# A four-layer cross-attention kernel: when two slots' score maxima, one query split and the keys of layer 1 are made

## What was changed

Three edits. First, the table of quads: before, slot 3 made the maxima of quads 23 to 27 and slot 4 those of 28 to 32, one quad in four steps. After, slot 3 makes 23 to 29, with two quads in each of its third and fourth group of four steps (steps 8 to 15), and slot 4 makes 30 to 32 in its last twelve steps; quads 25 to 29 are all of slot 5. Second, the key hop `K` stands at step 3 rather than step 1 in slots 4 to 7. Third, VectorE's subtraction in the split of the queries that slot 3 projects in its last step (the queries of slot 6) stood at step 0 of slot 4, after that step's `steer` and maxima; it now stands in the tail of slot 3, between the copies of its last five heads.

```diff
-FIRST_QUADS = {-2: [[], [], [0], [1], [2]], -1: [[3], [], [], [], []], 0: [[4, 5], [6, 7], [8, 9], [10], [11, 12]]}
+FIRST_QUADS = {-2: [[], [], [0], [1], [2]], -1: [[3], [], [], [], []], 0: [[4, 5], [6, 7], [8, 9], [10], [11, 12]],
+               3: [[23], [24], [25, 26], [27, 28], [29]], 4: [[], [], [30], [31], [32]]}
...
-    "after text": dict(FULL=[0], PT=[4], K=[1], LATE=[2, 3], SEM=[6], SEMT=[7], V=[11], M=[14], AT=[9], WT=[14], OUT=[16],
+    "after text": dict(FULL=[0], PT=[4], K=[3], LATE=[2, 3], SEM=[6], SEMT=[7], V=[11], M=[14], AT=[9], WT=[14], OUT=[16],
                        EARLY=[17, 18], Q=[18]),
-    "steered": dict(FULL=[0], PT=[4], K=[1], LATE=[4, 4], SEM=[5], SEMT=[6], V=[14, 18], M=[13], AT=[7], OUT=[10],
+    "steered": dict(FULL=[0], PT=[4], K=[3], LATE=[4, 4], SEM=[5], SEMT=[6], V=[14, 18], M=[13], AT=[7], OUT=[10],
                     EARLY=[16, 18], Q=[17]),
...
-                    for key in parts_at(s * H + h):
-                        hop(key)
+                    if s * H + h != B * H:
+                        for key in parts_at(s * H + h):
+                            hop(key)
...
                 if s == B - 1:
                     for h in range(H - 5, H):
                         copy_text(s, h)
+                        if h == H - 4:
+                            for key in parts_at(B * H):
+                                hop(key)
```

## The computation

```python
# layer 1: x (4, 256, 160), context (4, 256, 256) = 77 text rows, then 179 image rows
q = x @ Wq
k_text, v_text = text @ Wk, text @ Wv
logits = einsum('bhqd,bhkd->bhqk', heads(q), heads(k_text)) * scale
text_out = softmax(logits) @ heads(v_text)
scores = einsum('bhqd,bhkd->bhqk', heads(q), heads(ip @ Wk_ip)) * scale
text_probs = softmax(q @ k_text.T * scale)      # over all 160 channels
q_sem = text_probs @ text
sem = einsum('bqc,bnc->bqn', q_sem, ip) * scale
fused = scores + 0.5 * sem[:, None]
ip_probs = softmax(fused) * spatial_mask
x = (text_out + ip_probs @ heads(ip @ Wv_ip)) @ Wout + bout + x
```

## Where the time went without the edit

| | before |
|---|---|
| median of three runs | 639.74 us |
| the profiled execution, its own time | 643.69 us |
| its span in the profile | 641.9 us |
| mean granted TensorE clock | 0.91 |
| TensorE busy | 557.0 us (87%) |
| VectorE busy | 390.3 us (61%) |
| ScalarE busy | 385.7 us (60%) |
| GpSimd busy | 153.4 us (24%) |
| TensorE's share of the chain that ended last | 62% |
| VectorE's share of that chain | 19% |

### Profiler output for the unedited kernel

The page is one execution under the profiler, slowest core; times in us unless marked ns, Lnnn a source line. Parts: engine busy times, 40 slices in busy tenths (PEclk is TensorE's granted clock), DMA queues, the critical chain, the costliest instruction groups (busy, mean ns, idle before and its releaser), DMA issues.

```text
span 641.9 us, 12259 instructions
## 1 busy us (share of the span) xinstructions
PE 557.0 (87%) x4084; PEld 363.5 (57%) x4084; DVE 390.3 (61%) x1588; ACT 385.7 (60%) x963; POOL 153.4 (24%) x259
## 2 busy tenths in 40 slices
PE   8277999989999999997787978888899899888884
PEld 4134776767777777774454545455565565554442
DVE  1365556544455455428765899987867878768121
ACT  2123556676577567655845677786756665656661
POOL 6101100200110010004334475751411211112021
PEclk9555899999999999997776789899988999999997
DMA  4967410440171031003114041423533425310100
GB/s 136 239 113 178 114 56 23 122 98 8 32 200 51 3 86 42 9 16 85 29 39 92 10 119 34 105 65 77 131 71 71 110 71 106 77 29 0 28 11 10
DMA packets 61201, 46.45 MB, mean 72 GB/s; under 512 B 4281, under 2 KB 59641, under 8 KB 61141
## 3 DMA queue, kind: packets, MB, share of 16 engines
q1 hardware_dynamic: 58469, 43.62, 28.7%
q10 hardware_dynamic: 2672, 2.05, 1.3%
HBM read 28.05 MB, written 17.61 MB: 71 GB/s over the span
## 4 chain that ended last, share of the span: by engine, by line
PE 62%; DVE 19%; ACT 9%; issue 4%; DMA 3%; POOL 2%; SPq 0%; DVEq 0%; POOLq 0%; ACTq 0%
PE bank L819 21%; PE bank L827 8%; DVE negmax L1275 8%; PE bank L741 6%; PE bank L848 5%; PE bank L789 5%; PE bank L883 4%; PE bank L725 4%; ACT probs L1048 4%; PE bank L796 3%; DVE bank L1302 2%; DVE bank L1290 2%; DMA qstack<-q_dram 2%; DVE rest L1412 2%; PE bank L919 1%
## 5 line engine op out<-in xcount | busy, mean ns | idle before, releaser
L1275 DVE TENSOR_REDUCE negmax<-bank 128x2 f32<-128x154 f32 (+5 forms) x640 | 202.2, 369 | 19.2 <-PE bank L725 18.3
L1048 ACT ACTIVATE probs<-bank 128x512 f32<-128x512 f32 x280 | 153.8, 596 | 50.8 <-PE bank L741 34.5
L819 PE MATMUL bank<-early_late,probs 128*128 128x269 f32 x640 | 164.4, 402 | 3.8 <-DVE parts_out L1313 3.6
L819 PEld LDWEIGHTS bank<-early_late,probs 128*128 128x128 f32 x640 | 117.8, 191 | 36.2 <-issue 9.5
L1081 ACT ACTIVATE bank<-bank 128x256 f32<-128x256 f32 x160 | 59.4, 371 | 65.0 <-PE bank L819 63.8
L741 PE MATMUL bank<-qstack,kstack 54*128 54x256 bf16 (+1 forms) x640 | 66.1, 285 | 32.8 <-ACT probs L1048 13.0
L725 PE MATMUL bank<-kstack,qstack 48*128 48x256 bf16 x640 | 68.3, 291 | 16.0 <-DMA qstack<-q_dram 10.0
L1313 DVE COPY parts_out<-bank 128x13 f32<-128x13 f32 x160 | 26.0, 169 | 70.6 <-ACT bank L1081 70.0
L741 PEld LDWEIGHTS bank<-qstack,kstack 54*128 54x128 bf16 (+1 forms) x640 | 20.0, 95 | 85.5 <-ACT probs L1048 44.6
L1598 POOL TENSOR_TENSOR steered<-steered,semk 128x512 f32<-128x512 f32 x40 | 51.2, 1281 | 57.9 <-ACT steered L1028 57.9
L1576 POOL TENSOR_TENSOR early_late<-vals_wide,colscale 128x26 f32<-128x26 f32 x80 | 17.1, 236 | 174.2 <-PE bank L819 173.2
(11 more groups left out here) (117 smaller groups left out, 708.9 us busy)
## 6 DMA issues: line engine op xcount, KB each, us to landing
kstack<-k_dram SPq DMA_DIRECT2D x32, 240.0 KB
qstack<-q_dram SPq DMA_DIRECT2D x32, 240.0 KB, 4.7
k_dram<-ksplit SPq DMA_DIRECT2D x16, 240.0 KB, 3.7
q_dram<-qsplit SPq DMA_DIRECT2D x16, 240.0 KB, 2.3
k_dram<-ksplit SPq DMA_DIRECT2D x16, 160.0 KB, 2.9
q_dram<-qsplit SPq DMA_DIRECT2D x16, 160.0 KB, 2.0
early_late<-in_text SPq DMA_DIRECT2D x4, 512.0 KB
early_late<-in_text SPq DMA_DIRECT2D x4, 496.0 KB
```

What stands on the lines that cost most here:

```text
L819: ins = mm(out[:, 0:E + COLS], probs[:, n % 8, c, qt * P:(qt + 1) * P], text[:, batch(s) % 2, n % RING, c, 0:E + COLS], start=(c == 0), st ...
L1048: nc.scalar.activation(probs[:, n % 8].rearrange("p c q -> p (c q)"), source, ACT.Exp, scale=SCALE).then_inc(probs_ready, 1)
L1275: return nc.vector.tensor_reduce(dst[:, :, g:z], src[:, :, lo:hi].rearrange("p s (g k) -> p s g k", g=z - g), AX.X, ALU.max, negate=True)
```

## Measured

Slower: a run takes 2.2% more time than it did.

The changed kernel takes 653.76 us (median of four runs, 652.51 to 657.91); the kernel before, measured beside it, 641.01 us. The ratio is 1.0225, with a 95% interval of 1.0196 to 1.0254: the change makes the kernel slower by 2.25%. The profiled execution of the kernel after has a span of 651.9 us, at a mean granted TensorE clock of 0.918 (before 0.91). So the whole span's clock tells nothing; the busy time of each engine is the same to 1.4 us (TensorE 558.4 us busy, VectorE 390.8). What grew is waiting, and the time that the same matmuls take, in one place.

The account below looks back on a forecast made before the run. It took TensorE to bound slot 3, and VectorE to stand in the chain at slot 4's start: 639.7 - 6.6 + 3.2 = 636.3 us, range 631.0 to 641.0, with 0.94 for within 2%.

Parts of the forecast that it names:

- moving the keys from step 1 to step 3 of slots 4 to 7 is neutral: Slots 4 to 7: moving the key work to step 3 costs nothing, as the key stack is wanted a slot later.
- the eight units of maxima and the query split, taken out of slot 4, give 6.6 us on its path: Slot 4's start: 4.6 us saved from moved maxima (two thirds of 6.9 us VectorE time), 2 us from the query split.
- slot 3 pays 3.2 us, 1.7 of added matmuls and 1.5 of stalls: Slot 3: 16 added matmuls of 0.107 us on limiting TensorE, plus 1.5 us stalls from eight consecutive steps with maxima pairs.
- Its sum for these two parts, -3.4 us: Slots 3 and 4 together: 6.6 us saved and 3.2 us added, taking 639.7 us to 636.3 us.
- a denser TensorE may hold the clock in slot 4: Slot 4's first 20 us: denser TensorE work may raise the clock from 0.85 and then 0.50; no time was assigned.
- The way to the other side that it named: Slot 3: four extra maxima pairs delay text products by 6.9 us, plus 1.7 us matmuls, giving 641.7 us; no separate chance.

## Review

### Why the prediction was wrong

The kernel works through 16 slots, one per layer and batch, of 20 steps each, one per head; the keys made in a slot are those of three slots later. The prediction was 636.3 us, a gain of 3.4 us; the kernel takes 653.76 us. One step failed and carries the result: that moving the keys from step 1 to step 3 of slots 4 to 7 is neutral, since their stack is wanted a slot later.

**The main cause is the key projection and split at step 3 of slots 6 and 7.** With the keys moved and nothing else changed, the kernel takes 655.40 us, 1.0222 of before; with the whole change but the keys of these two slots back at step 1, 641.09 us, 1.0004. The premise was true and beside the point: in the changed kernel's slots 4 to 7 no matmul waits for the transfer of a key stack. But the split shares engines that work in program order, and a PSUM bank, with work that is wanted in the same slot (for the bank TensorE's transposes wait 0.58 us at 376.50, until VectorE's part of the key split has read it). The chain that ended last in the changed kernel, slot 6, shows it:

```profile
370.29 1.84 PE bank L849 x8
372.13 1.83 PE bank L797 x16
373.96 1.06 PE bank L849 x8
...
375.05 0.60 ACT ksplit L1029
...
375.67 0.69 DVE rest L1413
376.36 0.62 DVE bank L1303
...
378.11 0.53 ACT ksplit L1029
...
378.70 1.16 POOL ksplit L1590
379.87 0.43 POOL parts_out L1615
...
380.37 0.32 POOL attn L1618
...
381.57 1.08 PE bank L927 x4
```

Read from the top: projection (L849), ScalarE's, VectorE's and GpSimd's parts of the key split, and only behind them GpSimd's sums for the attention output (`parts_out`, `attn`), which the transposes at 381.57 wait for. With the keys of slots 6 and 7 early, that is back at step 1, the chain of the same slot is

```profile
369.37 0.49 ACT ksplit L1029
...
369.88 0.69 DVE rest L1413
...
375.24 0.23 DVE parts_out L1449
...
375.55 0.45 POOL parts_out L1615
...
377.27 0.63 PE bank L927 x4
```

The split is long over, and the sums follow VectorE's own work at once. The transposes start 3.83 us later in the changed kernel (23.39 against 19.56 us from slot 5's copy of the transposed maxima, a landmark that each slot has once). The Trainium skill, page "PSUM — Partial Sum Buffer", section "Engine vs sequencer instructions", says that ScalarE's, VectorE's and GpSimd's queues are strict FIFO; the trace agrees, as GpSimd's sum at 379.87 starts when its key subtraction of 378.70 ends, although VectorE's pair of `parts_out` that feeds it had run from 378.74 to 379.23.

**Much of the loss comes through TensorE's clock.** TensorE's timeline at the start of slot 6, changed kernel, shows the empty steps (in brackets the idle time before, and who ended it):

```profile
366.89 0.39 PE L742 MATMUL bank<-qstack,kstack 54*128 54x256 bf16 x4 [0.91 <-DVE negmax L1291]
367.11 0.40 PE L726 MATMUL bank<-kstack,qstack 48*128 48x256 bf16 x4
369.68 0.40 PE L742 MATMUL bank<-qstack,kstack 54*128 54x256 bf16 x4 [2.17 <-DVE negmax L1291]
...
381.57 1.08 PE L927 MATMUL bank<-ident,attn 128*80 128x128 f32 x4 [2.01 <-POOL attn L1618]
...
383.54 1.99 PE L828 MATMUL bank<-attnT,wo 80*80 80x256 f32 x4
```

and with the keys of slots 6 and 7 early the projection lies where the gap was:

```profile
366.42 0.40 PE L742 MATMUL bank<-qstack,kstack 54*128 54x256 bf16 x4 [0.91 <-DVE negmax L1291]
...
366.96 2.02 PE L849 MATMUL bank<-ctxT,wk 128*80 128x77 f32 x16
369.20 0.40 PE L742 MATMUL bank<-qstack,kstack 54*128 54x256 bf16 x4 [0.23 <-DVE negmax L1291]
...
378.58 1.09 PE L828 MATMUL bank<-attnT,wo 80*80 80x256 f32 x4
```

Twice TensorE waits some 2 us with little work around the wait, and each time its granted clock falls from 1.00 to 0.50, from 2.4 to 1.2 GHz. Busy time in the changed kernel ahead of and behind the first fall, then at the second (stretch, length, PE, PEld, DVE, ACT, POOL, clock, DMA, GB/s):

```profile
368.18:370.18 2.00, 0.50 (x8) 0.36 (x8) 2.00 (x10) 1.32 (x4) 1.92 (x4) 1.00 0.45 123
370.18:372.18 2.00, 2.00 (x15) 1.40 (x16) 2.00 (x12) 1.66 (x3) 2.00 (x2) 0.55 0.13 36
380.18:382.18 2.00, 0.61 (x3) 0.57 (x4) 1.28 (x9) 1.07 (x3) 1.83 (x5) 0.61 0.16 43
382.18:384.18 2.00, 2.00 (x13) 0.92 (x12) 0.96 (x3) 1.40 (x3) 0.81 (x2) 0.50 0.51 134
```

Behind the first gap the first half of the projection and the values product take 1.84 and 1.83 us. Behind the second, each half of the output projection takes 1.99 us where it takes 1.09 with the keys early, and the slot's rest, from the transposes to its own maxima copy, takes 11.04 us rather than 8.17: TensorE is busy for all of the 11.04 us at a mean clock of 0.58, with the keys early for 7.06 us at 1.00 with the same work. The Trainium skill, page "TensorE: Matmul & The Clock Gate", section "HAM oscillation — how this bites in real kernels", describes a kernel whose DMA waits between bursts of matmuls throttle the clock anew each time. The trace agrees in kind: there each wait is longer than the burst of about 2 us of matmuls ahead of it, and here the waits of 2.17 and 2.01 us, for VectorE and GpSimd, stand behind bursts of 0.6 and 1.6 us. A second key projection on TensorE in the empty steps, whose result nothing reads, kept the clock at 1.00 through the real one and cut slot 6 from 34.43 to 32.88 us in spite of the added work, but the wait for GpSimd and the slow stretch behind it stayed.

Slot 6 takes 6.70 us more than with its keys early (34.43 against 27.73 us). With TensorE's projection put back at step 1 and only the split late, it takes 3.08 us more, 1.01 of them up to the transposes and 2.07 behind them, where the clock is 0.67 on average. The late projection makes the other 3.62, and filling the gap with the unread projection takes 1.55 of those back. In slot 7 the two parts are 3.88 and 2.92 us. In whole runs the steps are 1.0004 (keys early), 1.0100 (split late), 1.0174 (projected twice) and 1.0225 (the change) of the kernel before. Behind the transposes the loss, 2.87 of the 6.70 us, is the slow clock's, since TensorE never waits there. Ahead of them, in the other 3.83 us, TensorE's same matmuls take 1.83 us longer (16.03 against 14.20 us busy) and the rest is waiting; the two are not separated further, since each makes the other longer. The second fall comes behind the wait for GpSimd: with the projection put back at step 1 and the split late, it comes behind the same wait of 2.01 us.

The prediction's other steps:

- That the eight units of maxima and the query split, taken out of slot 4, give 6.6 us on its path: mis-sized. From slot 3's last block of text products to slot 4's maxima copy the kernel gained 2.5 us (37.42 against 39.89 us; 1.6 us with the keys back at step 1). VectorE's work left as foreseen, but the semantic softmax, ScalarE and the key split bound the same stretch right behind it. Among them are VectorE's two multiplies of the semantic softmax (`pfull`): they covered 2.49 us from 293.70 on, while GpSimd worked on its query split and on scores, and 0.42 us in the kernel before and with the keys back at step 1. Why they took longer the runs don't show.
- That slot 3 pays 3.2 us, 1.7 of added matmuls and 1.5 of stalls: nearly right. It paid 2.27 us, from slot 2's maxima copy to its own last block of text products (77.68 against 75.41 us), and so much in every kernel with the moved maxima. The matmuls at their measured 0.106 us are 1.7 us of that, so the stalls came to some 0.6 us; the trace shows one wait of TensorE for VectorE's maxima there, 0.50 us at 251.67.
- Its sum for these two parts, -3.4 us, stands against -1.4 us measured with the keys left at step 1 (0.9978, interval 0.9946 to 1.0009, of 641.29 us), which is not told apart from zero. Up to slot 4's maxima copy the changed kernel's gain of 2.5 us and its loss of 2.3 us nearly cancel. Its further gain of 3.2 us from there to slot 5's copy (39.19 against 42.42 us) can't be put down to the change: the kernel with the doubled projection has the same program up to there and took 42.39 us.
- That a denser TensorE may hold the clock in slot 4: it did not, 0.50 in 300 to 310 us before and after (in the 10 us ahead of that 0.93 rather than 0.85, but 0.77 with the keys back at step 1). The clock did matter, but in slots 6 and 7 and the other way.
- The way to the other side that it named, text products of slot 3 held up by all of the added maxima's VectorE time, was not the one that came.

### What to carry to other kernels

When work is moved because its result is wanted late, look not at who wants the result but at what stands behind the work on each in-order engine, and at which buffer it holds: here a key split that nobody awaited came to stand ahead of sums that the whole slot awaited. See each stage by itself before a move that holds for several: the same move cost nothing that shows in slots 4 and 5, which have another product of TensorE at their start, and 6.7 and 6.8 us in slots 6 and 7, which have none (whether this is the reason was not tested). Time the parts of a bundled change alone; the two harmless edits and the costly one were told apart by one run. And before an absolute time is read as gain or loss, compare the two executions at a landmark ahead of the change: here they stood 1.5 us apart already.

### What the runs showed of the hardware that was not expected

In slot 6 of the changed kernel TensorE waited 0.91 and 2.17 us with 0.6 us of matmuls between the waits, and the granted clock fell from 1.00 to 0.50: the first half of the next projection ran at 1.2 GHz and took 1.84 us, the second half, at 2.4 GHz again, 1.06. With the keys early, waits of 1.34 and 1.28 us in the same slot left the clock at 1.00. Adding 2.0 us of matmuls that nothing reads in the place of the gap kept 2.4 GHz (granted clock 1.00 from 370 to 376 us in the kernel with the doubled projection) and made slot 6 1.55 us shorter, though the clock fell again later in that slot.

What a fall costs depends on what the slot waits for. In the kernel before, the clock also fell for a while in slot 6 (0.91 on average up to the attention transposes). The transposes came 19.59 us behind slot 5's maxima copy, and 19.56 us in the kernel whose keys of slots 6 and 7 alone are early, with the clock at 1.00 all the way: VectorE, busy for 18.66 of the 19.59 us, was the limit there. And a slow clock is not seen in a span's mean: the changed kernel's 0.918 is above the 0.91 of the kernel before, though in slots 6 and 7 it had 0.80 against 0.94.
